# Routed experts of a transformer layer: the down products in three fp16 parts, four result buffers, other places for weights

**Profile.** One profiled execution on the slowest core, in us unless ns is written; L12 is line 12 of the kernel. 1 busy time (PEld: TensorE's weight loads), 2 busy tenths in 40 slices (PEclk: granted clock), 3 DMA queues, 4 the chain that ended last, 5 costly groups with the idle time before them and its releaser, 6 DMA issues.

```text
span 1165.7 us, 28803 instructions
## 1 busy us (share of the span) xinstructions
PE 1093.0 (94%) x9641; PEld 494.2 (42%) x9641; DVE 773.1 (66%) x1331; ACT 538.4 (46%) x1140; POOL 494.4 (42%) x552
## 2 busy tenths in 40 slices
PE   5986899999999998999999989999999999999998
PEld 3533333333333332454444545444444554444443
DVE  6875999999999993788899234333334343339374
ACT  3312688888888889346303123323223333222010
POOL 6741243343343343448819445554455555420000
PEclk9988999999999999999999999999999999999999
DMA  8276122322331310342000677658665677629360
GB/s 243 52 176 145 34 51 43 67 57 41 67 56 41 67 36 2 129 152 82 1 1 1 207 263 241 214 183 286 217 225 183 204 269 247 207 91 305 120 216 37
DMA packets 71960, 153.28 MB, mean 131 GB/s; under 512 B 18372, under 2 KB 19780, under 8 KB 71908
## 3 DMA queue, kind: packets, MB, share of 16 engines
q1 hardware_dynamic: 50484, 109.50, 31.7%
q0 software_dynamic: 19776, 41.48, 11.2%
q10 hardware_dynamic: 1648, 1.58, 0.4%
HBM read 223.90 MB, written 41.42 MB: 228 GB/s over the span
## 4 chain that ended last, share of the span: by engine, by line
PE 57%; DVE 16%; issue 10%; another core or an unknown queue 7%; ACT 5%; DMA 2%; SPq 2%; POOL 1%; DVEq 0%; ACTq 0%; POOLq 0%
PE PS L1324 12%; PE PS L1447 8%; PE PS L1429 7%; DVE maxes L1519 6%; PE PS L1464 5%; PE PS L1238 5%; PE PS L1187 4%; PE PS L1119 4%; DVE max_low L1519 4%; PE PS L1216 3%; ACT att L990 2%; PE PS L1291 2%; PE PS L1407 2%; PE PS L1408 1%
## 5 line engine op out<-in xcount | busy, mean ns | idle before, releaser
L990 ACT ACTIVATE att<-PS 128x512 f32<-128x512 f32 x576 | 312.5, 595 | 42.7 <-PE PS L1216 36.3
L1238 PE MATMUL PS<-att,v_head 128*32 128x256 f32 (+1 forms) x2560 | 178.6, 370 | 0.9 <-POOL att L779 0.9
L1519 DVE TENSOR_REDUCE maxes<-PS 128x2 f32<-128x1024 f32 (+2 forms) x192 | 172.8, 939 | 3.3 <-PE PS L1124 3.1
L1324 PE MATMUL PS<-XN,att 128*128 128x512 f16 x768 | 167.1, 379 | 1.8 <-ACT w_att L1050 1.8
L905 POOL DMA_INDIRECT w_att<-xn_rows,idx x96 | 98.5, 1026 | 147.8 <-DVE w_att L1842 72.1
L1519 DVE TENSOR_REDUCE max_low<-PS 128x2 f32<-128x1024 f32 x128 | 153.3, 1208 | 11.4 <-PE PS L1119 9.5
L1824 DVE TENSOR_TENSOR w_att<-w_att,PS 128x128 f32<-128x128 f32 x96 | 27.4, 285 | 185.0 <-ACT w_att L1073 170.1
L779 POOL TENSOR_SCALAR_AFFINE_SELECT att<-att 128x512 f32<-128x512 f32 (+1 forms) x96 | 74.9, 787 | 132.6 <-ACT att L990 131.8
L1119 PE MATMUL PS<-att 48*128 48x512 f16 (+7 forms) x768 | 117.1, 329 | 13.3 <-DMA att<-ring 5.6
L1216 PE MATMUL PS<-att 50*128 50x512 f16 (+1 forms) x640 | 112.1, 363 | 15.5 <-ACT att L990 13.1
L914 POOL DMA_INDIRECT choice_y<-w_att,idx_y x96 | 97.3, 1013 | 50.9 <-issue 31.1
(11 more groups left out here) (198 smaller groups left out, 1604.1 us busy)
## 6 DMA issues: line engine op xcount, KB each, us to landing
ring<-in_L_ffn_wg_dram SPq DMA_DIRECT2D x96, 512.0 KB
XT<-in_L_ffn_wg_dram SPq DMA_DIRECT2D x96, 512.0 KB
ring<-in_L_ffn_wd_dram SPq DMA_DIRECT2D x96, 256.0 KB
XT<-in_L_ffn_wd_dram SPq DMA_DIRECT2D x96, 256.0 KB
ring<-choice_y SPq DMA_DIRECT2D x16, 1024.0 KB, 7.6
att<-q_stacks SPq DMA_DIRECT2D x60, 192.0 KB, 3.9
att<-k_stacks SPq DMA_DIRECT2D x60, 96.0 KB, 4.0
xn_rows<-ring SPq DMA_DIRECT2D x16, 256.0 KB, 3.3
```

The lines of the kernel that those rows point to most:

```text
L990: act.activation(probs[:, n0 % RING, u * BANK:(u + 1) * BANK], bank((2 * n0 + u) % EXP_BANKS), ACT.Exp, scale=HD ** -0.5 / QK_SCALE ** 2). ...
L1238: mm = pe.matmul(PS[32 * r:32 * r + 32, at:at + qn], v_head[b][:, kt, :], probs[:, (NS * b + s) % RING, a:a + qn], start=s in (0, NS0), st ...
L1324: mm = pe.matmul(bank(2 * (n % 2) + k), shared_w[:, 2 * k + w, C * s + c, at:at + P], v[:, c, tokens], start=(c == 0 and w == 0 and v is x ...
L1519: last = dve.reduce_max(out, src, AXX)
```

**Timings so far.**

- median of three runs: 1182.41 us (1171.51, 1182.41, 1182.68)
- the profiled execution: 1167.54 us, its span 1165.7 us
- TensorE's mean granted clock: 0.990 of full speed
- PE / PEld busy: 1093.0 us (94%) / 494.2 us (42%)
- DVE / ACT / POOL busy: 773.1 us (66%) / 538.4 us (46%) / 494.4 us (42%)
- DMA: 153.28 MB, 131 GB/s in the mean
- routed experts, first up product to next shared product: about 662 to 1038 us of the span

**Task.**

```python
logits = flat @ router_w
scores = softmax(logits)
_, topk_idx = top_k(logits + router_bias, 4)            # 4 of 64 experts a token
topk_scores = take(scores, topk_idx); topk_scores /= topk_scores.sum(-1)
g = silu(einsum('nd,edf->nef', flat, wg))               # D = 512 to F = 128
u = einsum('nd,edf->nef', flat, wu)
routed = einsum('ne,nef,efd->nd', comb, g * u, wd)      # F = 128 back to D = 512
```

**Change tried.** Down products: the down weights of a pair are cut in the loop into two fp16 parts. ScalarE makes the high part, scaled by 64 (down_high), VectorE the rest (down_low). The turned hidden rows stay in their two parts: turn_hidden writes them to separate column ranges, and ScalarE instead of VectorE copies both to fp16 (hidden_turned). expert_down then runs, for each lane, high rows by high weights, high rows by low weights, low rows by high weights, six fp16 products for two fp32 ones. The factor 1/(32 x 64) is taken out in VectorE's result copy.

Weights: up weights get buffers of their own (lane_up), those of lanes 4 to 7 in other parts of XT; down weights have one buffer for each pair (pair_down) and one semaphore for it. A down load waits until the low part of the pair's previous weights is made, not for the products. The first load's wait for the shared down products moves from ahead of the up weights of pair 2 to behind those of pair 3, ahead of the down weights of pair 2.

Results: four buffers, four columns of addresses and four semaphores in place of two. A few tables move to another arena. VectorE's second tile is written out ahead of its loop.

```diff
@@ -333,14 +333,21 @@
             ([P, 2 * LANES], FP32), ([P, P], BF16), ([P, NTOK // SUB], FP32), ([P, TOPK, NT], FP32),
             ([P, 2 * LANES], FP32), ([P, LANES], U32), ([P, 2, PAIRS], FP32), ([P, TOPK, NT], FP32),
             ([P, TOPK, NT], FP32), ([P, TOPK, NT], FP32))
-        lane_w = [carve(ring, n * 3 * C * F, [P, 3, C * F])[0] for n in range(4)]
-        lane_w += [carve(flat_xt, n * 3 * C * F, [P, 3, C * F])[0] for n in range(4)]
+        W = 2 * C * F
+        lane_up = [carve(arena, at, [P, 2, C * F])[0]
+                   for arena, at in ((ring, 0), (ring, W), (ring, 2 * W), (ring, 3 * W),
+                                     (flat_xt, 6 * W), (flat_xt, 7 * W), (flat_xt, 4 * W), (flat_xt, 5 * W))]
+        pair_down = [carve(arena, at, [P, 2, D])[0]
+                     for arena, at in ((ring, 4 * W), (ring, 5 * W), (flat_xt, 0), (flat_xt, W))]
+        down_hi, down_lo = carve_all(flat_xt, 2 * W, *[([P, 2, 2 * D], F16)] * 2)
         xg, xgt, yb, sg, ht, hg = carve_all(w_att, 0, ([P, 4, 2 * D], F16), ([P, 2, D], FP32), ([P, 2, D], FP32),
-                                            ([P, 2, P], FP32), ([P, 2, P], FP32), ([P, 2, P], FP32))
+                                            ([P, 2, P], FP32), ([P, 2, P], FP32), ([P, 2, 2 * P], F16))
         ht_hi, ht_lo = carve_all(w_att, 4 * D + 2 * D + 2 * D + 6 * P, ([P, 2, P], F16), ([P, 2, P], F16))
+        yb_more, = carve_all(att, 12288, ([P, 2, D], FP32))
+        result = [yb[:, 0, :], yb[:, 1, :], yb_more[:, 0, :], yb_more[:, 1, :]]
         idx = sb("idx", [P, 4], U32)
-        idx_y = sb("idx_y", [P, 2], U32)
-        table_bits, table_a, table_b, tab_y = carve_all(flat_xt, 6144, *[([P, PAIRS], U32)] * 4)
+        idx_y = sb("idx_y", [P, JP], U32)
+        table_bits, table_a, table_b, tab_y = carve_all(att, 13824, *[([P, PAIRS], U32)] * 4)
         hot = [carve_all(arena, at, ([P, NT, 2 * PAIRS], F16), ([P, NT, SUB], F16))
...
@@ -628,26 +637,26 @@
                     codes.append(code)
                     wait(sp, e_up, JP * (i - 1) + j + 1)
-                    sp.dma_start(lane_w[n][:, 0:2, :].rearrange("p k f -> p (k f)"),
+                    sp.dma_start(lane_up[n][:, :, :].rearrange("p k f -> p (k f)"),
                                  wgu[bass.ds(code, 1), :, :].rearrange("o p f -> p (o f)"),
                                  bounds_check="skip_entire_dma").then_inc(lane_up_in[n], 16)
                 return codes
             def load_down(i, j, codes):
                 for n, code in zip((2 * j, 2 * j + 1), codes):
-                    wait(sp, e_down, JP * (i - 1) + j + 1)
-                    sp.dma_start(lane_w[n][:, 2, :], wd[bass.ds(code, 1), :, :].rearrange("o f d -> f (o d)"),
-                                 bounds_check="skip_entire_dma").then_inc(lane_down_in[n], 16)
+                    wait(sp, down_lo_done, JP * (i - 1) + j + 1)
+                    sp.dma_start(pair_down[j][:, n % 2, :], wd[bass.ds(code, 1), :, :].rearrange("o f d -> f (o d)"),
+                                 bounds_check="skip_entire_dma").then_inc(pair_down_in[j], 16)
             def load_pairs(i, first):
                 codes = []
                 for j in range(JP):
-                    if first and j == 2:
-
-                        sp.wait_ge(down_done, 4 * EARLY)
                     codes.append(load_up(i, j))
                     if j:
+                        if first and j == 3:
+
+                            sp.wait_ge(down_done, 4 * EARLY)
                         load_down(i, j - 1, codes[j - 1])
                 load_down(i, JP - 1, codes[JP - 1])
...
@@ -912,9 +921,9 @@
                 pool.wait_ge(idx_y_set, n + 1)
                 wait_alone(pool, yb_ready, n + 1, pool_passed)
                 pool.indirect_dma_start(out=choice_y[:, :],
-                                        out_offset=bass.IndirectOffsetOnAxis(ap=idx_y[:, j % 2:j % 2 + 1], axis=0),
-                                        in_=yb[:, j % 2, :], in_offset=None, bounds_check=TOPK * NTOK - 1,
-                                        oob_is_err=False).then_inc(yb_stored[j % 2], 16)
+                                        out_offset=bass.IndirectOffsetOnAxis(ap=idx_y[:, j:j + 1], axis=0),
+                                        in_=result[j], in_offset=None, bounds_check=TOPK * NTOK - 1,
+                                        oob_is_err=False).then_inc(yb_stored[j], 16)
             pool.wait_ge(table_ready, 1)
...
@@ -1080,6 +1089,19 @@
             def next_tokens(i, j):
                 act.activation(idx[:, j:j + 1], tab_t[:, bass.ds(j * LANE_TILES + i, 1)], ACT.Copy).then_inc(idx_set, 1)
+            def hidden_turned(n, j):
+                act.wait_ge(e_turn, n + 1)
+
+                wait(act, e_down, n - 1)
+                act.activation(hg[:, j % 2, :], bank(6 + j % 2, 2 * P), ACT.Copy).then_inc(e_turned, 1)
+
+            def down_high(n, j, i):
+                act.wait_ge(pair_down_in[j], 32 * (i + 1))
+
+                wait(act, e_down, n - 1)
+                act.activation(down_hi[:, j % 2, :], pair_down[j][:, :, :].rearrange("p l d -> p (l d)"), ACT.Copy,
+                               scale=W_SCALE).then_inc(down_hi_done, 1)
+
             def expert_pairs(i, first, last):
                 for j in range(JP):
                     n = JP * i + j
@@ -1089,6 +1111,9 @@
                             next_tokens(i + 1 + (j + 1) // JP, (j + 1) % JP)
                     silu(n, j)
                     e_high(n, j)
+                    if not (first and j < 1):
+                        hidden_turned(n - 1, (j - 1) % JP)
+                    down_high(n, j, i)
             act.wait_ge(table_ready, 1)
             for j in range(JP):
@@ -1099,6 +1124,7 @@
             with act.Fori(1, LANE_TILES - 1) as i:
                 expert_pairs(i, False, False)
             expert_pairs(LANE_TILES - 1, False, True)
+            hidden_turned(PAIRS - 1, JP - 1)
             act.wait_ge(e_down, PAIRS)
...
@@ -1446,24 +1472,26 @@
                         at = (2 + j % 2) * BANK
                         mm = pe.matmul(PS[l * SUB:(l + 1) * SUB, at:at + 2 * F],
                                        xgt[:, j % 2, c * P + l * SUB:c * P + (l + 1) * SUB],
-                                       lane_w[2 * j + l][:, 0:2, c * F:(c + 1) * F], start=(c == 0), stop=(c == C - 1))
+                                       lane_up[2 * j + l][:, :, c * F:(c + 1) * F], start=(c == 0), stop=(c == C - 1))
                 mm.then_inc(e_up, 1)
             def turn_hidden(n, j):
                 pe.wait_ge(e_hidden_lo, n + 1)
                 wait(pe, e_turned, n - 1)
-                pe.matmul(bank(6 + j % 2, P), ht_hi[:, j % 2, :], ident_h[:, :], start=True, stop=False)
-                pe.matmul(bank(6 + j % 2, P), ht_lo[:, j % 2, :], ident_h[:, :], start=False, stop=True).then_inc(e_turn, 1)
-
-            def expert_down(n, j, i):
-                for l in range(2):
-                    pe.wait_ge(lane_down_in[2 * j + l], 16 * (i + 1))
+                at = (6 + j % 2) * BANK
+                pe.matmul(PS[:, at:at + P], ht_hi[:, j % 2, :], ident_h[:, :], start=True, stop=True)
+                pe.matmul(PS[:, at + P:at + 2 * P], ht_lo[:, j % 2, :], ident_h[:, :], start=True, stop=True)\
+                  .then_inc(e_turn, 1)
+
+            def expert_down(n, j):
+                pe.wait_ge(down_lo_done, n + 1)
                 pe.wait_ge(e_turned, n + 1)
                 wait(pe, yb_ready, n - 1)
-                for l in range(2):
-                    mm = pe.matmul(PS[l * SUB:(l + 1) * SUB, (4 + j % 2) * BANK:(5 + j % 2) * BANK],
-                                   hg[:, j % 2, l * SUB:(l + 1) * SUB], lane_w[2 * j + l][:, 2, :],
-                                   start=True, stop=True)
+                for v, w in ((0, down_hi), (0, down_lo), (1, down_hi)):
+                    for l in range(2):
+                        mm = pe.matmul(PS[l * SUB:(l + 1) * SUB, (4 + j % 2) * BANK:(5 + j % 2) * BANK],
+                                       hg[:, j % 2, v * P + l * SUB:v * P + (l + 1) * SUB],
+                                       w[:, j % 2, l * D:(l + 1) * D], start=(v == 0 and w is down_hi), stop=v == 1)
                 mm.then_inc(e_down, 1)
...
@@ -1828,36 +1856,38 @@
                 dve.scalar_tensor_tensor(out=ht_lo[:, j % 2, :], in0=ht[:, j % 2, :], scalar=H_SCALE,
                                          in1=ht_hi[:, j % 2, :], op0=ALU.mult, op1=ALU.subtract).then_inc(e_hidden_lo, 1)
-            def hidden_turned(n, j):
-                dve.wait_ge(e_turn, n + 1)
-
+            def down_low(n, j):
+                dve.wait_ge(down_hi_done, n + 1)
                 wait(dve, e_down, n - 1)
-                dve.tensor_scalar(hg[:, j % 2, :], bank(6 + j % 2, P), 1 / H_SCALE, None, ALU.mult).then_inc(e_turned, 1)
-
-            def expert_y(n, j, i, count):
-
-                wait(dve, yb_stored[j % 2], 16 * count)
```

(40 more changed lines are left out.)

**Predicted.** TensorE's own work was taken to bound the routed experts, 3.67 us a pair. Terms -21 - 2.2 - 1 + 1.7 = -22.5 us took the profiled 1167.5 to 1145, plus 7 gave 1152; range 1128 to 1190.

**Outcome.** The edit saved 4.0% of the run time.

The changed kernel takes **1130.84 us** (median of ten runs, 1125.32 to 1134.40), the kernel before 1177.54 us (ten runs, 1171.51 to 1186.33). The ratio is 0.9596, 95% interval 0.9565 to 0.9626: 46.7 us, 4.0% less. The profiled executions are 1130.88 and 1167.54 us, 36.7 apart. All of that lies in the routed experts: from the first up product to the next shared product they took 375.75 us (662.23 to 1037.98), now 338.87 (662.36 to 1001.23).

A forecast was written before the change was run, and what follows sets the result against it.

The forecast's parts named there:

- the forecast's own range: Whole kernel: 1138 to 1167 us around the forecast of 1152, chance 0.48.
- the first rival: Routed experts: late signals fade because ScalarE's longer round spaces the index columns; 1128 to 1140 us, chance 0.20.
- Part 1: Down products on TensorE: six fp16 products take 0.79 us instead of 1.01, saving 21 us in 96 pairs.
- Part 2: Added ScalarE and VectorE work per pair: both fit the 3.45 us step, with 0.27 and 0.5 us spare; cost nothing.
- My rival of 1320 us: Routed experts: VectorE's low half and POOL shut each other out, making the step 5.5 us; about 1320 us, chance 0.03.
- Part 3: Down-weight loads: 8.5 us from issue to use against 7.1 for a transfer; cost nothing, bounds 0 and 6 us.
- Part 4: Start of the routed experts: earlier up weights of lanes 4 to 7 save 2.15 us of TensorE idle, bounds 0 and 3.
- Part 5: Four result buffers, against VectorE's waits for a scatter: 1 us saved, bounds 0 and 3.
- Part 6: End of the routed experts: 5.15 us behind the last silu instead of 3.43, costing 1.7 us, bounds 0 and 3.
- stalls by late signals are kept at 20 us: Routed experts: 26 ScalarE silus waiting for late TensorE signals, 0.76 us of TensorE each, stay at 20 us.
- The second rival: Routed experts: late up-product signals delay VectorE's low half, costing TensorE 2.6 us a case; 1175 to 1200 us, chance 0.17.
- The gap of the medians: Whole kernel before: listed runs' median 14.9 us above the profiled execution, place unknown; half, 7 us, added to the forecast.

The follow-up runs named there:

- a_lateup: The changed kernel with the wait for the shared down products ahead of the up weights of pair 2, as before; 1138.10 us, ratio 0.9614.
- b_4buf: The kernel before with the change's four result buffers, columns of addresses and store semaphores; 1179.97 us, ratio 1.0025.
- a_2buf: The changed kernel with two result buffers, columns of addresses and store semaphores again; 1197.10 us, ratio 1.0115.
- a_nolow: The changed kernel with VectorE making the low part of the weights for only 8 of 1024 columns; 1188.68 us, ratio 1.0042.
- b_dvepad: The kernel before with one unread two-input VectorE operation of 1024 columns more per pair; 1160.66 us, ratio 0.9872.
- b_poolpad: The kernel before with a POOL memset of 512 fp16 columns between each pair's gather and scatter; 1148.03 us, ratio 0.9760.
- a_nolow_pad: The changed kernel with the low part made for only 8 columns and a 512-column POOL memset between gather and scatter; 1147.13 us, ratio 0.9683.

**Why the prediction was right or wrong.**

The time lies in the range, near its lower end, and outside the forecast's own range of 1138 to 1167. That the whole range holds it is owed to the first rival, which it came out as, and for another reason than the rival gave: that is luck.

*Part 1, right.* Six products were to take 0.79 and a step 3.45; they took 0.77 and 3.43. The halves run together, and the weight loads hide: six of them, 0.11 us each in the trace, and 0.65 of products would be 1.3 us in turn. (The Trainium skill's rule of "TensorE: Matmul & The Clock Gate", Part 3, would have made the group dearer by an estimated 0.32; it did not show.) 22.8 us against 21.

*Part 2, right in its cost, wrong in its dismissal.* The low half takes 1.21 us and both engines fit. But I set aside a hold between VectorE and POOL because a subtraction of 0.29 us was not lengthened. That row shows VectorE's side alone, and a short operation. A hold is there, and POOL is the one that waits: 1.62 us a scatter. The Trainium skill, "SBUF — State Buffer", section "SBUF: two separate sides", also says that POOL cannot write the descriptors of its DMAs while VectorE runs an operation in a two-port performance mode, which locks POOL out of a shared port pair. The low half has two SBUF inputs, and no run here shows whether it holds that port; its effect is alike, as the scatter shows that ends 0.90 us behind it. My rival of 1320 us had the right two engines and the wrong loser.

*Part 3, right.* ScalarE waited 1.3 us for down weights, inside 0 to 6.

*Part 4, right.* 2.6 us against 2.2, and a_lateup shows where.

*Part 5, wrong in kind.* The four buffers have no price of their own: 0 on the kernel before (b_4buf), 61 us in the changed one (a_2buf), up to 20 of them the clock's.

*Part 6, right.* From the last silu to the next shared product 5.07 us against 5.15 reckoned. Timeline of ACT and PE, beside the earlier trace rows:

```profile
996.16 0.28 ACT L1082 ACTIVATE w_att<-PS 128x128 f32<-128x128 f32 x1 [0.56 <-PE PS L1473]
...
1001.23 5.14 PE L1350 MATMUL PS<-XN,att 128*128 128x512 f16 x23
```

*The sum's failed term* is "stalls by late signals are kept at 20 us": of 21.7 us 8.5 were left. That is 13.1 us where I had taken 1 (part 5), 12 of the 14 by which the profiled executions beat the sum (36.9 against 22.5). The first rival had them fade by ScalarE's spacing; a_nolow kept that spacing and had 34 late silus. What took them away is the hold on POOL's scatters (a_nolow, b_dvepad), and a memset on POOL helps as well (b_poolpad; a_nolow_pad, where 0.009 of 0.045 stays lost). So the step of the prediction that failed is the one that costed VectorE's low half at nothing for the other engines, and so kept the late signals as they were. My reading of the earlier trace rows named the right engine, but "while POOL issues without a pause" was too coarse: in the changed kernel POOL starts each issue 0.31 us behind the one before, and signals come in time.

*The second rival* was real too: a_nolow is that kernel, at 1188.68 us inside its 1175 to 1200, by another late signal than it named and with a case costing 1.2 us and not 2.6. One operation, which I had priced at nothing, decided between the two.

*The gap of the medians*, which I carried over by half: the changed kernel's profiled execution is at its median, while that of before was 10 us below its own. So the gap went with the change. That it was stalls which vary from run to run would fit, but no trace of a slower execution of the kernel before was looked at.

**What to carry to other kernels.**

An operation that is free where it runs can still set the pace of another engine: before costing one at nothing, find the like of it in the trace and look at the durations on the other engines beside it, and at which of the two started first. Where signals of an engine arrive late while POOL issues many indirect DMAs, put something short between them; that was worth 2.4% on the kernel before without touching the work, and nothing that could be shown on the changed one. Parts of a change don't add up where stalls feed back, so undo each within the change, not only on the kernel before.

**What the hardware showed that I had not expected.**

An indirect DMA's issue on POOL that starts while VectorE is inside a two-input operation of 1024 columns (1.21 us) ends some 0.89 us after that operation, up to 2.1 us in place of 1.0. One that started before it keeps its time: 1.01 to 1.03 us in 7 scatters of the changed kernel, 1.02 in the mean of 44 issues of b_dvepad. VectorE's operation takes the same time in either order.

Signals of TensorE come up to some 3.5 us late where POOL issues gather and scatter pairs at 2.64 us (26 to 39 late silus in four kernels), seldom or less often where a memset or VectorE's hold stretches the pair to 3.1 to 3.4 us (0 to 23 in the kernels of the table). By what way POOL's issuing holds TensorE's signals no run here shows.
